# Second bias gathered and added by VectorE, one weight gather per tile, key choices behind all norms, router factors on VectorE and ScalarE

**Profiler page.** How to read it: one execution, slowest core, us unless ns; L and a number is a source line. 1 busy time by engine, 2 the same in 40 slices (tenths; PEclk the granted TensorE clock), 3 DMA queues, 4 the chain that set the end, 5 groups by cost and what they waited for, 6 DMA issues and landing times.

```text
span 936.9 us, 16317 instructions
## 1 busy us (share of the span) xinstructions
PE 839.9 (90%) x5534; PEld 705.2 (75%) x5535; DVE 397.4 (42%) x1186; ACT 286.0 (31%) x742; POOL 402.1 (43%) x461
## 2 busy tenths in 40 slices
PE   4889997279999999999997669999668999999998
PEld 4778886168888888888885668888546777777766
DVE  4568885800110000000003367887583434443465
ACT  2345552023333333333331214555211212121211
POOL 3412211467777777677732100011025676676100
PEclk9989998579999999999998879999879999999999
DMA  7800202076666666666635900100001222212262
GB/s 233 276 1 24 69 24 68 3 234 173 180 175 174 170 174 172 170 170 171 169 68 185 333 2 7 35 30 24 23 2 36 61 68 61 64 62 71 79 195 84
DMA packets 63937, 101.18 MB, mean 108 GB/s; under 512 B 9380, under 2 KB 49887, under 8 KB 63879
## 3 DMA queue, kind: packets, MB, share of 16 engines
q0 software_dynamic: 24960, 61.40, 24.2%
q1 hardware_dynamic: 38151, 38.81, 12.9%
q10 hardware_dynamic: 768, 0.20, 0.1%
HBM read 81.74 MB, written 18.64 MB: 107 GB/s over the span
## 4 chain that ended last, share of the span: by engine, by line
PE 86%; DVE 7%; DMA 2%; issue 2%; POOL 1%; ACT 1%; ACTq 0%; DVEq 0%; SPq 0%; POOLq 0%
PE PS L1437 16%; PE PS L1446 14%; PE PS L1510 13%; PE PS L1529 8%; PE PS L1315 7%; PE PS L1299 5%; PE PS L1334 3%; PE PS L1229 3%; PE PS L1278 3%; PE PS L1520 2%; PE PS L1351 2%; PE PS L1206 2%; PE PS L1501 1%; PE PS L1427 1%; PE PS L1343 1%
## 5 line engine op out<-in xcount | busy, mean ns | idle before, releaser
L1437 PE MATMUL PS<-arena,W 128*128 128x128 f32 x1248 | 151.6, 280 | 2.1 <-ACT arena L685 2.1
L1510 PE MATMUL PS<-W 128*128 (+1 forms) x440 | 151.6, 468 | 0.9 <-ACT W L711 0.9
L1437 PEld LDWEIGHTS PS<-arena,W 128*128 128x128 f32 x1248 | 144.2, 194 | 7.2 <-ACT arena L685 2.8
L697 ACT ACTIVATE arena<-PS,arena 128x128 f32<-128x128 f32 x312 | 89.1, 369 | 191.2 <-PE PS L1437 191.2
L1446 PE MATMUL PS<-W,arena 128*128 x624 | 141.2, 379 | 0.8 <-DVE arena L1083 0.8
L1083 DVE TENSOR_SCALAR arena<-PS,share 128x256 f32<-128x256 f32 x39 | 18.9, 484 | 266.6 <-PE PS L1449 266.6
L1446 PEld LDWEIGHTS PS<-W,arena 128*128 128x128 f32 x624 | 115.5, 190 | 15.1 <-issue 1.0
L447 POOL TENSOR_SCALAR small<-small 128x1 f32<-128x1 f32 (+1 forms) x48 | 10.6, 220 | 265.0 <-DVE small L912 205.5
L1510 PEld LDWEIGHTS PS<-W 128*128 128x128 f32 x440 | 80.5, 193 | 29.3 <-issue 1.8
L471 POOL DMA_INDIRECT share<-shares,row_of x78 | 74.0, 949 | 23.8 <-issue 23.8
L498 POOL DMA_INDIRECT W<-in_L_ffn_w_dram,w1row x78 | 73.7, 945 | 23.6 <-issue 19.7
(11 more groups left out here) (223 smaller groups left out, 1133.2 us busy)
## 6 DMA issues: line engine op xcount, KB each, us to landing
W<-in_L_ffn_w_dram SPq DMA_DIRECT2D x8, 1024.0 KB, 12.0
rows<-XN SPq DMA_DIRECT2D x32, 128.0 KB, 1.7
arena<-parts SPq DMA_DIRECT2D x16, 256.0 KB, 3.9
W<-in_L_ffn_w_gate_dram SPq DMA_DIRECT2D x8, 352.0 KB, 8.0
W<-in_L_ffn_w_up_dram SPq DMA_DIRECT2D x8, 352.0 KB, 8.2
X<-in_x_dram SPq DMA_DIRECT2D x4, 512.0 KB, 10.5
sums<-X SPq DMA_DIRECT2D x2, 1024.0 KB, 5.1
X<-sums SPq DMA_DIRECT2D x4, 512.0 KB, 5.4
```

The costliest lines, as they stand in the source:

```text
L697: last = nc.scalar.activation(FB["HT"][:, u, 4 * s + c], PS[:, 2 * u + s, c * P:(c + 1) * P], ACT.Gelu, bias=BC[:, u, 4 * s + c:4 * s + c ...
L1437: last = nc.tensor.matmul(PS[:, 2 * u + s, c * P:(c + 1) * P], W1S[:, q, k, (4 * s + c) * P:(4 * s + c + 1) * P], FB["XT"][:, u, k], start ...
L1510: last = nc.tensor.matmul(PS[:, 2 * u + s, 0:F1], FS["XT"][:, u, k], W1a[:, bass.ds(ex * WG1 + (s * KC + k) * F1, F1)], start=k == 0, stop ...
```

**Starting point.**

| | us |
|---|---|
| median of 3 runs | 937.37 (936.07 to 937.54) |
| the profiled execution | 938.75 |
| its span | 936.9 |
| PE busy | 839.9 (90%) |
| DVE busy | 397.4 (42%) |
| ACT busy | 286.0 (31%) |
| POOL busy | 402.1 (43%) |

**Task.**

```python
x = x + jnp.tanh(g_xattn[0]) * _L0_xattn_ref(_layernorm(x), ctx, W_qkv, W_proj, b_proj)
x = x + jnp.tanh(g_ffn[0]) * _L0_ffn_ref(_layernorm(x), gate_w, w1, b1, w2, b2)
x = x + jnp.tanh(g_xattn[1]) * _L1_xattn_ref(_layernorm(x), ctx, Wq, Wkv, Wc)
x = x + jnp.tanh(g_ffn[1]) * _L1_ffn_ref(_layernorm(x), gate_w, w_gate, w_up, w_down, sw_gate, sw_up, sw_down, shared_gate_w)

# _L0_ffn_ref: 8 experts, the best 2 of each row
topk_scores, topk_idx = jax.lax.top_k(gate_scores, TOP_K)
h = jax.nn.gelu(jnp.einsum('td,edf->etf', xf, w1) + b1[:, None, :], approximate=False)
y = jnp.einsum('etf,efd->etd', h, w2) + b2[:, None, :]

# _L1_xattn_ref: each row's best context row is chosen; the chosen rows are the keys and values
scores = jnp.einsum('bld,bmd->blm', qp, kv)
idx = jnp.argmax(scores, axis=-1)
mem = jnp.take_along_axis(kv, idx[..., None], axis=1)
```

**Modification.**

- The second bias: the split on GpSimd, the selection on VectorE and the bias matmul go. GpSimd gathers each tile's bias row into 128 partitions (`fetch_bias`), and VectorE adds it to the result of the down matmuls before the multiplication by the shares. TensorE's next down waits for that addition (`y_read`) and no longer for the multiplication.
- The weights: partition p takes rows 2p and 2p + 1 of the first weights in one gather, so that the transposes of the rows take every second element.
- The second attention: the first choice stands one pair later, and the other three with their counts and values behind all norms.
- The routers: one factor of the places is built by VectorE and one by ScalarE, each whole, in place of both by GpSimd in halves.

```diff
@@ -219,7 +215,7 @@
         BC = arena[:, 2 * F0 + NS * FC0:2 * F0 + (NS + 2) * FC0].rearrange("p (u c) -> p u c", c=FC0)
-        SEL = AW[0:3 * NE, 0, 0:P].bitcast(BF16).rearrange("p (u q) -> p u q", u=2)
+        B2S = AW[:, 0, 0:2 * D].rearrange("p (u d) -> p u d", u=2)
@@ -266,8 +259,8 @@
         E = [sems("gathered_0 gathered_1 xs_t xt_copied h_ready h_act yt_ready "
-                  "y_copied y_added x_stored shares_stored share_here_0 share_here_1 "
-                  "sel_down bias_set w1_here_0 w1_here_1 w1_here_2 w1_here_3", "0"),
+                  "y_copied y_read y_added x_stored shares_stored share_here_0 share_here_1 "
+                  "bias_here_0 bias_here_1 bias_set w1_here_0 w1_here_1 w1_here_2 w1_here_3", "0"),
              sems("xs_loaded_0 xs_loaded_1 xs_loaded_2 xs_loaded_3 gathered_0 gathered_1 gathered_2 gathered_3 xs_t xt_copied h_ready h_act h_mul h_t ht_copied "
@@ -403,40 +396,6 @@
-        def tiles_of(pool, L):
-            r, n = R[L], NG // 2
-            pool.wait_ge(r["routed"], 2)
-            for part in range(2):
-                g = slice(part * n, (part + 1) * n)
-                nc.gpsimd.tensor_tensor(R_ht[:, g, 0], R_hi[:, g], R_g[:, g, None].to_broadcast([P, n, NS]), ALU.mult)
-                nc.gpsimd.tensor_scalar(R_ht[:, g, 1], R_hi[:, g], pcol, None, ALU.mult).then_inc(r["tiles_set"], 1)
-        def split_biases(pool, own):
-            pool.wait_ge(U["bias_loaded"], 64)
-            b, rest, high, mid = bst, b_rest, b_high, b_mid
...
-            own.done(nc.gpsimd.tensor_tensor(b2t[:], rest, mid, ALU.add))
-            pool.sem_inc(U["bias_split"], 1)
-            yield
         def pool_layer(pool, L, own):
@@ -458,12 +417,8 @@
                                             ALU.add).then_inc(a["xb_added"], 1)
-            split = split_biases(pool, own) if L == 0 else iter(())
             for t in range(NT):
                 rstd(NPAIR + t + 1, t % 4, 1)
-                next(split, None)
-            tiles_of(pool, L)
             def fetch_share(i):
@@ -478,6 +433,14 @@
                                         ).then_inc(e[f"gathered_{i % 2}"], 16)
+            def fetch_bias(i):
+                if i >= 2:
+                    pool.wait_ge(e["y_read"], i - 1)
+                pool.indirect_dma_start(B2S[:, i % 2], None, b2,
+                                        bass.IndirectOffsetOnAxis(ap=texp[:, i:i + 1].bitcast(U32), axis=0)
+                                        ).then_inc(e[f"bias_here_{i % 2}"], 16)
@@ -494,10 +457,10 @@
                     pool.wait_ge(e["h_ready"], 2 * (i - WB) + 2)
-                for k in range(KC):
-                    pool.indirect_dma_start(W1S[:, i % WB, k], None, w1.rearrange("e r n -> (e r) n"),
-                                            bass.IndirectOffsetOnAxis(ap=w1row[:, i, k:k + 1], axis=0)
-                                            ).then_inc(e[f"w1_here_{i % WB}"], 16)
+                pool.indirect_dma_start(W1S[:, i % WB].rearrange("p k n -> p (k n)"), None,
+                                        w1.rearrange("e (r k) n -> (e r) (k n)", k=KC),
+                                        bass.IndirectOffsetOnAxis(ap=w1row[:, i:i + 1], axis=0)
+                                        ).then_inc(e[f"w1_here_{i % WB}"], 16)
@@ -514,7 +477,7 @@
             if L == 0:
-                pool.wait_ge(r["w1_rows"], 2)
+                pool.wait_ge(r["w1_rows"], 1)
                 fetch_w1(0)
@@ -536,10 +499,15 @@
                 fetch_share(i)
+                if i < 2:
+                    fetch_bias(i)
                 if i >= 4:
                     add_rows(i - 4)
+                    fetch_bias(i - 2)
             for i in range(NS - 4, NS):
                 add_rows(i)
+                if i + 2 < NS:
+                    fetch_bias(i + 2)
@@ -676,6 +642,8 @@
                 nc.scalar.activation(wgt[:, 2], wgt[:, 2], ACT.Exp, scale=-1.0).then_inc(r["exp_out"], 1)
+            act.wait_ge(r["routed"], 2)
+            nc.scalar.activation(R_ht[:, :, 1], R_hi, ACT.Copy, scale=pcol).then_inc(r["tiles_set"], 1)
@@ -723,8 +691,6 @@
             act.dma_start(b1f[:], b1).then_inc(U["bias_loaded"], 16)
-            for part in range(3):
-                act.dma_start(bst[part * NE:(part + 1) * NE], b2).then_inc(U["bias_loaded"], 16)
             act.dma_start(TG[:, 0:2], g_xattn.partition_broadcast(P)).then_inc(U["gates_loaded"], 16)
@@ -859,14 +825,14 @@
                     build_values(p // 4)
-                if L and p >= 3 and p % 2:
-                    choose((p - 3) // 2)
-                if L and p == 5:
-                    spread(0)
-                if L and p == 7:
-                    count(0)
-                    build_values(0)
+                if L and p == 4:
+                    choose(0)
             if L:
+                choose(1)
+                spread(0)
+                choose(2)
+                count(0)
+                build_values(0)
                 choose(3)
@@ -1024,6 +990,9 @@
                                     HIGH[:, :, None].to_broadcast([P, NG, NS]), ALU.is_equal).then_inc(r["routed"], 1)
+            dve.wait_ge(r["routed"], 2)
+            nc.vector.tensor_tensor(R_ht[:, :, 0], R_hi, R_g[:, :, None].to_broadcast([P, NG, NS]),
+                                    ALU.mult).then_inc(r["tiles_set"], 1)
             if L == 0:
@@ -1036,10 +1005,9 @@
                 row = R_c[:, 208:208 + NS]
-                own.done(nc.vector.tensor_scalar(row, tex, float(D), pcol, ALU.mult, ALU.add))
-                for k in range(KC):
-                    nc.vector.tensor_scalar(w1row[:, :, k], row, float(k * P), None, ALU.add).then_inc(r["w1_rows"], 1)
-                nc.vector.tensor_scalar(selc[:], tex[0:3 * NE], rmod, None, ALU.is_equal
+                own.done(nc.vector.tensor_scalar(row, tex, float(P), pcol, ALU.mult, ALU.add))
+                nc.vector.tensor_copy(w1row[:], row).then_inc(r["w1_rows"], 1)
+                nc.vector.tensor_scalar(selc[:], tex[0:NE], pcol[0:NE], None, ALU.is_equal
                                         ).then_inc(r["w1_rows"], 1)
@@ -1058,14 +1026,6 @@
-            def select(i, u, later=True):
-                if later:
-                    dve.wait_ge(e["yt_ready"], i - 1)
-                nc.vector.tensor_copy(SEL[:, u], selc[:, bass.ds(i, 1)].to_broadcast([3 * NE, P])
-                                      ).then_inc(e["sel_down"], 1)
             def choose_bias(i, u, later=True):
@@ -1080,7 +1040,10 @@
                     dve.wait_ge(e["y_added"], h * 32 + (16 * u - 16))
-                nc.vector.tensor_scalar(FB["Y"][:, u], PS[:, 6, 0:D], share[:, bass.ds(h * 2 + u, 1)],
+                dve.wait_ge(e[f"bias_here_{u}"], h * 16 + 16)
+                nc.vector.tensor_tensor(FB["Y"][:, u], PS[:, 6, 0:D], B2S[:, u], ALU.add).then_inc(e["y_read"], 1)
+                dve.wait_ge(e["y_read"], h * 2 + u + 1)
+                nc.vector.tensor_scalar(FB["Y"][:, u], FB["Y"][:, u], share[:, bass.ds(h * 2 + u, 1)],
                                         None, ALU.mult).then_inc(e["y_copied"], 1)
@@ -1090,7 +1053,6 @@
                 if not (fixed and i == 0):
-                    select(i - 1, up, later=not (fixed and i < 3))
                     keep_y(hp, up)
@@ -1099,7 +1061,6 @@
             over_quads(dve, step_gelu)
-            select(n - 1, (n - 1) % 2)
             keep_y((n - 1) // 2, (n - 1) % 2)
@@ -1172,8 +1133,6 @@
-            own.done(nc.vector.scalar_tensor_tensor(rmod, bm[:, 1:2], -float(NE), prow, ALU.mult, ALU.add))
-            own.done(nc.vector.scalar_tensor_tensor(rmod, bm[:, 2:3], -2.0 * NE, rmod, ALU.mult, ALU.add))
             dve_router(dve, 0, own)
@@ -1363,7 +1322,7 @@
                     values(1)
-                if L and p == 7:
+                if L and p == 8:
                     tally(0)
@@ -1401,7 +1360,7 @@
                 pe.wait_ge(r["places_set"], part + 1)
-                pe.wait_ge(r["tiles_set"], part // 2 + 1)
+                pe.wait_ge(r["tiles_set"], 2)
                 for g in range(part * NG // 4, (part + 1) * NG // 4):
@@ -1424,7 +1383,8 @@
                 for k in range(KC):
-                    last = nc.tensor.transpose(PS[:, 7, k * P:(k + 1) * P], FB["XS"][:, u, k * P:(k + 1) * P], ident[:])
+                    last = nc.tensor.transpose(PS[:, 7, k * P:(k + 1) * P],
+                                               FB["XS"][:, u].rearrange("p (r k) -> p k r", k=KC)[:, k], ident[:])
                 last.then_inc(e["xs_t"], 1)
@@ -1441,18 +1401,17 @@
                 pe.wait_ge(e["h_act"], i * 2 + 2)
-                pe.wait_ge(e["y_copied"], i)
+                pe.wait_ge(e["y_read"], i)
                 for c in range(FC0):
                     last = nc.tensor.matmul(PS[:, 6, 0:D], FB["HT"][:, u, c], W0b[:, bass.ds(ex * W0E + c * D, D)],
-                                            start=c == 0, stop=False)
-                pe.wait_ge(e["sel_down"], i + 1)
```

(39 more changed lines are left out.)

**Estimate beforehand.** TensorE was taken to bound the first-layer expert tiles, VectorE's key choices the stretch before the second attention, GpSimd's factors the first router. Terms of 9.5, 10, 1.7 and 0.8 us sum to 22: 915.5 us forecast, range 907 to 926.

**Effect.** Faster: a run takes 3.1% less time than it did.

The kernel after takes 908.58 us (median of 4 runs, 907.72 to 909.16) where the one before took 937.45 beside it; the ratio is 0.9686, 95% interval 0.966 to 0.9713. The profiled execution has a span of 907.4 us against 936.9: 29.5 us less.

What follows compares the result with a forecast made beforehand.

Steps and rivals of the forecast that it cites:

- four terms that sum to 22 us: Expert tiles about 9.5 us, key choices about 10, first router about 1.7, second router about 0.8.
- TensorE sets the pace of the 39 tiles, and the added work stays behind it: First feed-forward layer, 215 to 500 us: TensorE hardly idles; VectorE's extra operation and the bias gather stay behind its work.
- The removed matmul is worth 0.25 us a tile, 9.5 us: First-layer expert tiles: dropping the second-bias matmul, 278 ns of TensorE each, gives 38 x 0.25, about 9.5 us.
- The bias gather takes the slot of the second weight gather on GpSimd: First-layer expert tiles: the bias gather uses the GpSimd issue slot left by the second weight gather, behind TensorE's work.
- The strided transposes are free: First-layer expert tiles: transposes reading every second element were taken to cost nothing.
- The key choices behind the norms give 10 us: Before the second attention: TensorE waits while VectorE does key choices between norms; moving them behind the norms gives about 10 us.
- The forecast's own step, 12 to 14 us: Before the second attention: four pairs, 25 us from first to third choice, should take 12 to 14 us.
- The first router gives 1.7 us: First router: VectorE and ScalarE build one factor each; VectorE becomes the limit up to the row gather, about 1.7 us gained.
- The second router gives 0.8 us: Second router: 1.5 us added to VectorE's chain, about 2 removed as GpSimd's interference ends; about 0.8 us gained.

**Why the prediction was right, and which terms were mis-sized.**

The forecast was 915.5 us with a range of 907 to 926, from four terms that sum to 22 us; measured were 908.58 us, 29 us less than before and 1.6 us inside the range. Two of the causes named carry the result: the expert tiles of the first layer (14.8 us of the 29.5 between the traces), where the removed bias matmul made each of 39 tiles 0.39 us shorter, and the key choices (9.9 us). The 7.5 us by which the traces exceed the sum are 5.3 in the tiles, 2.7 at the start, 1.0 in the first router and 0.4 in the second attention, less 1.8 in the second router and 0.1 in the key choices.

**TensorE sets the pace of the 39 tiles, and the added work stays behind it: right.** The up matmuls begin every 7.26 us in place of 7.65. TensorE waits 0.7 us in all for VectorE's addition of the bias in that stage. With only the gathered bias and the single weight gather changed, the kernel took 920.8 us against 938.0, with the same 7.26 us a tile; the tiles' stage was 293.6 us in place of 308.8, and 308.6 and 308.8 in two other traces with the old code.

**The removed matmul is worth 0.25 us a tile, 9.5 us: the direction right, the term mis-sized; it was 0.39, 15 us.** The forecast started from its 278 ns of busy time. Its own slot was only 0.21 us; the other 0.18 us lay beside it. Each matmul's stationary operand (its weights) is first loaded into TensorE. For this matmul it has 24 rows among loads of 128. Its load began with the matmul and not ahead of it, after 0.33 us of idle load path, and the next load of 128 rows began with its own matmul too. The runs name the cause: moving the semaphore wait from in front of that matmul changed nothing (937.9 us, 7.65 us a tile); f32 over 8 rows in place of bf16 over 24 made a tile 8.07 us and the kernel 952.4; the same bf16 matmul over 128 rows, 104 of them zero, made a tile 7.36 us and the kernel 922.4, with a slot of 0.11 us for the whole matmul. So 0.29 us of a tile (7.65 less 7.36) was the price of a stationary operand of few rows; of the 0.11 us that is left the change gained 0.10, as its strided transposes cost 0.01. The Trainium skill, page "TensorE: Matmul & The Clock Gate", section "Step-by-step: what each phase is for", says that loads are pulled ahead of running matmuls when the row groups do not conflict or the load goes to the background buffer; the 128-row loads here do run ahead. Its section "LDWEIGHTS (loading the stationary operand)" says that the load's time goes by its columns and not by its rows; the busy time of the load agrees (0.09 us for 24 rows, 0.10 for 128, both bf16 with 128 columns), but what the matmul with its load costs the stream fell by 0.29 us a tile with the rows alone, so the busy time of a load is not its price.

**The bias gather takes the slot of the second weight gather on GpSimd: right, and a condition of the gain.** With the bias gathered but the weights still in two gathers, GpSimd issued without a pause for 8.2 us a tile, TensorE waited 0.4 to 0.9 us for its weights in most tiles after the first dozen, and the kernel took 945.0 us, 0.8% slower than before. The forecast did not say how near that was: in the kernel after, GpSimd's work with its 0.30 us between issues fills about 6.9 of the 7.26 us.

**The strided transposes are free: nearly.** A transpose went from 273 to 282 ns and its weight load from 143 to 199 ns, hidden behind matmuls; the pair costs 0.23 us of a tile in place of 0.22.

**The key choices behind the norms give 10 us: right in the mechanism; the 10 holds for the profiled execution, and two other traces have 13.** Between the traces the stage is 9.9 us shorter. With that move alone the kernel took 925.1 us against 938.0, and the first measurement of the rows to the first scores took 39.0 us in place of 52.3: 13 us. In the profiled execution of the full change this stretch is 42.0 us: TensorE came out of the first choice at the lower of its two clock levels, 1.2 GHz (3.41 us for eight query matmuls, 1.73 in the run with the move alone), with a granted clock of 0.83 over the stretch against 0.89. That is not a cost of the other parts: a kernel that differs from the full change only in the second router, behind this stretch, took 38.6 us for it, with 1.73 us for the same eight matmuls and a clock of 0.89. So which level TensorE had there differed between executions of the same code, worth about 3 us. The forecast's own step, 12 to 14 us from the end of the first choice through four pairs where it took 25, came out as 16.7 us (506.8 to 523.5) in the full change and 13.7 us (525.4 to 539.1, and 508.6 to 522.3) in the two other traces. That the forecast's 10 us match the traces' 9.9 so closely is therefore partly luck.

**The first router gives 1.7 us: it gave 2.7, of two causes.** The run without the new factors had 1.3 us of it (30.4 us from the first reduction to the first transposes, 31.7 before, 31.1 to 31.8 in five other traces with the old factors), and 1.4 remain for the factors. The step that the forecast priced, from the first reduction to GpSimd's gather of the rows, went from 26.2 us to 24.1, 2.1 in place of 1.7; it is 26.2 in the run without the new factors, where the first transposes follow that gather 4.3 us later and not 5.5. One weight gather in place of two ahead of the rows may give that; it was not tested alone. The comparisons of VectorE beside GpSimd's factors took 6.17 us, and 4.62 without. The Trainium skill, page "SBUF — State Buffer", section "Who interferes with whom", says that VectorE and GpSimd contend for one shared pair of ports and nothing else does; these two rows agree, and so do small operations behind them (0.62 us for the cast to `texp` beside GpSimd, 0.18 without).

**The second router gives 0.8 us: wrong, the stage behind it did not get shorter (262.8 us against 261.8).** VectorE's chain did become shorter, from 18.5 us to 17.5 (first reduction to the end of the router). What the forecast left out is the order in ScalarE's queue: the factor there waits for the router's comparison, and the copy that TensorE's first tile needs stands behind it. So TensorE idled 8.3 us and was still in its first eight up matmuls when VectorE was free at 662.1 us, where twelve had been done before; VectorE's first multiplication came 20.0 us after the first reduction and not 18.5. With the factor moved behind the second Silu it came after 17.5. The loss of 1.0 us itself is not shown: traces with the old router have 260.6 to 263.4 us for that stage, and the time with the factor moved, 907.6 us, cannot be told from 908.6.

**Left out of the sum: 2.7 us at the start and in the first attention.** About half of it is shown. Three transfers of the bias no longer stand ahead of the gates' and the projection bias' loads on ScalarE's queue: that load is issued at 2.34 us in place of 3.44, and TensorE's first matmuls of the chain start at 11.60 in place of 12.98 (11.66 in a second trace without the transfers, 13.26, 13.23 and 13.01 in three more with them). The rest is within what this stage moves by itself: the traces with the transfers take 160.7 to 162.4 us for it, the four without them 159.5, 159.7, 159.9 and 162.6.

**What to carry to other kernels.**

A small matmul in a dense stream costs what the tile length says, not its busy time: if its stationary operand has far fewer rows than its neighbours', pad it with zeros to 128 rows first; here that took 0.29 us off each tile of 7.65, 11 us in the stage, and the kernel took 922.4 us against 939.3. Compare a stage between two traces only beyond what it moves where the code is the same: here up to 3.4 us at the start and in the norms, and 0.5 in the tiles. Before putting a transfer on a queue, count the issues of one tile with the distance between them; idle time that a profile shows per gap contains that distance. When a side job is given to another engine's in-order queue, look at what stands behind it while it waits.

**What the runs showed of the hardware that was not expected.**

- Weight loads of 24 or 8 rows between loads of 128 rows were not run ahead, nor was the load after them: 0.29 us a time more for bf16 over 24 rows than over 128. Which row counts between 24 and 128 do this was not tried. For f32 over 8 rows the whole cost was 0.81 us, where a down matmul of the same columns takes 0.43.
- An indirect gather costs GpSimd about 0.95 us and the next starts 0.30 us later, whether it moves 1 MB in one, half of it, or 512 bytes of shares.
- TensorE's granted clock over the same stretch of code, with the same code ahead of it, was 0.83 in one execution and 0.89 in another, worth 3 us (42.0 and 38.6 us from the first measure of the rows to the first scores).
